# Attention with a gated expert layer on one core: which steps carry the projections of the next head

## The chip, the cores and the metric

The kernel runs on one core of one Trainium2 chip. The metric is the device time of one execution in microseconds. Before the change it is 1436.41 us, the median of 3 runs (1434.98 to 1440.17).

## The reference, cut to what matters

The input is x, 2048 tokens of 128 channels. It is normalised, and two branches are computed: attention with 16 heads of 64 channels, and a mixture of experts whose result, after a silu, multiplies the attention's output channel by channel. The sum with x is returned. The part that the change touches is the attention:

```python
xn = layernorm(x)
q, k, v = split(xn @ w_qkv.T)                 # 16 heads of 64
q = q * cos + rotate_half(q) * sin + fenc     # the same for k
dots = einsum('bhid,bhjd->bhij', q, k) * 64 ** -0.5
out = einsum('bhij,bhjd->bhid', softmax(dots), v)
s = out @ w_out.T + b_out
return x + s * silu(experts(xn))
```

## The kernel before

**Stages.** Until about 240 us the kernel normalises x, computes the experts and prepares head 0. The attention fills the time from there to about 1420 us, and a short tail stores the result. Every factor is held as a high and a low half of 16 bits.

**Units and steps.** A head is worked through in four units of 512 queries, and a unit in eight steps of 256 keys, so a head has 32 steps, numbered 0 to 31 here (`sl` in the code), and the whole attention has 512. Heads come in pairs: the first of a pair is called even here, the second odd. All engines run through the same steps, each with its own lead:

- TensorE (PE) in step L computes the scores of step L + 3 (L591 and L592, two tiles of 128 keys by 512 queries, tile 1 first and then tile 0) and the probabilities times v of step L (L615, L617, L618, 24 small matmuls).
- ScalarE (ACT) turns the scores into 16 bit probabilities (L750) and takes them again in full precision, for the part that POOL handles (L758) and for the part that DVE handles (L761).
- DVE subtracts the 16 bit probabilities from the full ones for tile 0 (`low_probs`, L1019), POOL does so for tile 1 (L1143). From step 16 of a head on, POOL does both tiles of every odd step.
- The two buffers of the scores alternate. The scores of tile 0 of step L + 3 can only be written when DVE's `low_probs` of step L + 1 has read that buffer (`pl_dve`).

**Work beside the steps.** The function `items` lists for every step the extra work. Each item is a piece of PE work into one of three banks of `ps_a` (`aux`), which DVE (or ACT for one kind) then reads; a bank is free again after that (`aux_free`). The kinds are:

- `max`: two matmuls in nearly every step for an upper bound of a later unit's scores (L427), each reduced by DVE (L915).
- `turn_max`: in step 2 of every unit, steps 2, 10, 18 and 26 of a head. PE turns the maxima (L431); DVE reduces them first (L1014) and then writes two rows (L922, L924), and SyncE (SP) moves these by DMA into the operand of the scores of the next unit.
- `proj`: four times a head, at the steps in `PROJ_AT`. PE projects 512 tokens to q and k of the next head with three matmuls (L405 to L407); DVE multiplies the result by cos and by sin (L930, L932, the turns `turn1` and `turn2`); SP swaps rows with four DMAs (L337); POOL adds fenc and sums (L1130, L1132, `rope_add`) at the steps in `ADD_AT`; ACT takes the high half one step later (L694, `high_part`), and POOL the low half two steps later (L1106, `low_part`). `turn1` and `turn2` have two buffers each, so the turns of chunk c wait for `low_part` of chunk c - 2 (`lo_done`).
- `v`: four times a head, at steps 15, 17, 21 and 23.
- `turn_o` and `out_proj`: the finished 512 queries of a pair of heads are turned and multiplied by w_out, at steps 12 and 14, 20 and 22, 28 and 30 of odd heads, and at steps 4 and 6 of the even head that follows. DVE adds the product to the sum (L942).

PE runs an item of the third or fourth place in the midst of the 24 small matmuls of its step. DVE works through a step in the order first `max`, `low_probs`, second `max`, then the other items, so that what a `proj` adds stands ahead of the `low_probs` of the following step:

```python
for n, it in enumerate(work):
    aux(it, k, g, hn, False, 1 - hd % 2)
    k += 1
    if n == 0 and not (last and Ln >= PAIR_STEPS):
        low_probs(Ln, g)
```

POOL's order in a step is `low_probs`, `rope_add`, `low_part`, then in step 2 of a unit `normalise` (L1149), whose result `turn_o` needs two steps later at steps 4 and 12 and so on. On ACT, `take_sums` (L773) reads the finished sums of a unit in its step 7, between L750 and L758. Fifteen heads carry four `proj` each for the next one.

Of the kernel before, what the change touches and what calls it, by code (L numbers as in the profile page):

```python
# [48 lines left out]
MOVES_REST = 6  # L49
MAX_AT = 2  # L50

PROJ_AT = (0, 2, 6, 8)
ADD_AT = (3, 5, 9, 11)
V_AT = (15, 17, 21, 23)
NV = len(V_AT)
VT = NT // NV
# [23 lines left out]
def items(U, s, last):  # L80
# [9 lines left out]
    if not (last and a == 1):  # L90
        for kind, steps in (("proj", PROJ_AT), ("v", V_AT)):
            if sl in steps:
# [47 lines left out]
def program(nc, x, w_head, wqkv_all, wf, bf, four, cos, sin, w_out, b_out, rw, rb, w1, b1, w2, b2, sb2,  # L140
            expand, eye, out):
    ctx = ExitStack()
    with ctx:
# [519 lines left out]
        def _(act):  # L663
# [20 lines left out]
            def high_part(c, hn, first):  # L684

                if c == 0 and not first:

                    act.wait_ge(moved_max[0], DMA * MOVES_MAX * hn)
                    if hn > 1:
                        act.wait_ge(moved_max[1], DMA * MOVES_MAX * (hn - 1))  # L690
                        act.wait_ge(moved_max[2], DMA * MOVES_MAX * (hn - 1))
                    act.wait_ge(moved_rest, DMA * (2 + MOVES_REST * (hn - 1)))
                act.wait_ge(rope_sum, 4 * hn + c + 1)
                nc.scalar.activation(qk_hi[:, c * 512:(c + 1) * 512], turn1[:, c % 2, :], ACT.Copy).then_inc(hi_done, 1)  # L694
# [85 lines left out]
            def unit(U, g, k, last):  # L780
                for s in range(STEPS):
# [11 lines left out]
                    sl = STEPS * (U % NQ) + s  # L793
                    if sl - 1 in ADD_AT and not (last and U // NQ == 1):
                        high_part(ADD_AT.index(sl - 1), U // NQ + 1 + 2 * g, False)
                    if sl == SPLIT_AT and not last:
# [289 lines left out]
        def _(pool):  # L1086
# [17 lines left out]
            def low_part(c, hn):  # L1104
                pool.wait_ge(hi_done, 4 * hn + c + 1)
                G.tensor_tensor(qk_lo[:, c * 512:(c + 1) * 512], turn1[:, c % 2, :],  # L1106
                                qk_hi[:, c * 512:(c + 1) * 512], ALU.subtract).then_inc(lo_done, 1)
# [19 lines left out]
            def rope_add(c, hn):  # L1127

                pool.wait_ge(swap_done[c % 2], 4 * DMA * (2 * hn + c // 2 + 1))
                G.tensor_tensor(swapped[:, c % 2, :], swapped[:, c % 2, :], fenc[:, c * 512:(c + 1) * 512], ALU.add).then_inc(rope_a, 1)  # L1130
                pool.wait_ge(rope_a, 4 * hn + c + 1)
                G.tensor_tensor(turn1[:, c % 2, :], turn1[:, c % 2, :], swapped[:, c % 2, :], ALU.add).then_inc(rope_sum, 1)  # L1132
# [20 lines left out]
            def unit(U, g, k, last):  # L1153
# [3 lines left out]
                for s in range(STEPS):  # L1157
# [5 lines left out]
                    for it in items(U, s, last):  # L1163
                        k += 1
                    if prep and sl in ADD_AT:
                        rope_add(ADD_AT.index(sl), hn)
                    if prep and sl - 2 in ADD_AT:
                        low_part(ADD_AT.index(sl - 2), hn)
                    if sl == SPLIT_AT + 1 and not last:
# [71 lines left out]
```

## Time and profile before

| | us |
|---|---|
| median of 3 runs | 1436.41 |
| the profiled execution, its own time | 1436.87 |
| its span, first to last instruction | 1435.1 |
| PE busy | 1364.1 (95%) |
| DVE busy | 1244.4 (87%) |
| ACT busy | 1166.8 (81%) |
| POOL busy | 1114.8 (78%) |

Busy time counts from the start to the end of each instruction. On DVE and PE the next instruction starts before the one ahead has ended, so in what follows the spacing of starts tells how long an engine is held, and the idle time in brackets tells what it waited for. PEld is the loading of weights on TensorE, which runs ahead of the matmul that it belongs to. The granted clock of TensorE is 1.0 of full speed from 243 us to 1407 us.

### The profile page before, as it was taken

How to read it: one execution, taken by the hardware profiler on the slowest of the kernel's cores; microseconds unless marked ns; L12 is line 12 of the kernel's file. 1: busy time of each engine (PE TensorE's matmuls, PEld its weight loads, DVE VectorE, ACT ScalarE, POOL GpSimd, SP SyncE). 2: the span in 40 equal slices, each digit the busy share in tenths (PEclk: the TensorE clock that was granted, in tenths of full speed). 3: DMA queues.
4: the chain of work that ended last, by engine and by line, in shares of the span. 5: the costliest groups of instructions: out<-in, count | busy, mean ns of one | idle time of the engine just before them, and what ended most of it. 6: DMA issues, size and time to landing. Idle time of an engine off the chain costs nothing.

```text
span 1435.1 us, 42154 instructions
## 1 busy us (share of the span) xinstructions
PE 1364.1 (95%) x17520; PEld 904.2 (63%) x17520; DVE 1244.4 (87%) x2262; ACT 1166.8 (81%) x1846; POOL 1114.8 (78%) x993
## 2 busy tenths in 40 slices
PE   7879968999999999999999999999999999999997
PEld 5658733666666666666665666566666666666665
DVE  6757878999898989898989889988989899989883
ACT  4623415999899898988898889898998899999986
POOL 2657753979797978888788879887989797979766
PEclk8999977999999999999999999999999999999998
DMA  7000020202030302020111212120202020203101
GB/s 250 3 0 1 16 62 15 66 17 64 9 72 10 67 6 62 20 60 21 39 44 33 47 26 56 24 57 17 65 17 64 17 66 16 65 9 68 33 2 31
DMA packets 45903, 57.94 MB, mean 40 GB/s; under 512 B 10960, under 2 KB 30064, under 8 KB 44912
## 3 DMA queue, kind: packets, MB, share of 16 engines
q1 hardware_dynamic: 45712, 55.25, 16.3%
q8 instruction: 138, 2.26, 0.7%
q14 instruction: 53, 0.43, 0.1%
HBM read 12.09 MB, written 1.05 MB: 9 GB/s over the span
## 4 chain that ended last, share of the span: by engine, by line
PE 67%; DVE 13%; ACT 8%; POOL 5%; issue 4%; DMA 2%; SPq 1%; POOLq 0%; DVEq 0%; ACTq 0%
PE ps_s L591 12%; PE ps_s L592 11%; PE ps_a L427 11%; PE ps_o L618 6%; PE ps_o L617 6%; PE ps_o L615 6%; DVE max_p L915 4%; ACT ph L750 3%; DVE pl L1019 2%; PE ps_a L450 2%; DVE turn L930 2%; ACT pf L758 2%; DVE turn L932 2%; ACT ps_s L761 2%; PE ps_h L405 1%
## 5 line engine op out<-in xcount | busy, mean ns | idle before, releaser
L1143 POOL TENSOR_TENSOR pl<-pf,ph 128x512 f16<-128x512 f32 x640 | 731.8, 1159 | 206.6 <-ACT pf L758 204.2
L915 DVE TENSOR_REDUCE max_p<-ps_a 128x1 f32<-128x512 f32 x1024 | 687.9, 684 | 81.4 <-PE ps_a L427 71.1
L750 ACT ACTIVATE ph<-ps_s 128x1024 f16<-128x1024 f32 x512 | 529.4, 1034 | 116.2 <-PE ps_s L592 114.1
L617 PE MATMUL ps_o<-v,ph 128*128 128x64 f16 x4096 | 449.0, 193 | 0.0
L615 PE MATMUL ps_o<-v,ph 128*128 128x65 f16 x4096 | 448.4, 192 | 0.1
L618 PE MATMUL ps_o<-v,pl 128*128 128x65 f16 x4096 | 447.2, 192 | 0.0
L615 PEld LDWEIGHTS ps_o<-v,ph 128*128 128x128 f16 x4096 | 380.1, 97 | 68.0 <-ACT o_raw L773 0.6
L617 PEld LDWEIGHTS ps_o<-v,ph 128*128 128x128 f16 x4096 | 376.2, 96 | 69.8 <-issue 0.3
L591 PE MATMUL ps_s<-qm,km 128*128 128x512 f16 x1024 | 388.6, 380 | 20.2 <-DVE pl L1019 17.4
L427 PE MATMUL ps_a<-km,qm 128*128 128x512 f16 x1024 | 392.1, 385 | 4.5 <-DMA km<-qk_hi 3.7
L592 PE MATMUL ps_s<-qm,km 66*128 66x512 f16 x1024 | 390.3, 381 | 0.0
L618 PEld LDWEIGHTS ps_o<-v,pl 128*128 128x128 f16 x4096 | 377.5, 98 | 0.0
L758 ACT ACTIVATE pf<-ps_s 128x512 f32<-128x512 f32 x640 | 373.2, 609 | 0.0
L1019 DVE TENSOR_TENSOR pl<-ps_s,ph 128x512 f16<-128x512 f32 x384 | 261.8, 682 | 22.1 <-ACT ps_s L761 17.7
L761 ACT ACTIVATE ps_s<-ps_s 128x512 f32<-128x512 f32 x384 | 238.7, 622 | 0.0
L427 PEld LDWEIGHTS ps_a<-km,qm 128*128 128x128 f16 x1024 | 101.0, 99 | 138.5 <-DVE max_p L915 9.7
L591 PEld LDWEIGHTS ps_s<-qm,km 128*128 128x128 f16 x1024 | 99.4, 97 | 107.0 <-DVE pl L1019 54.6
L1093 POOL TENSOR_TENSOR hid_lo<-hid,hid_hi 128x512 fp32r<-128x512 f32 x80 | 107.8, 1354 | 50.6 <-DVE hid_hi L962 34.8
L592 PEld LDWEIGHTS ps_s<-qm,km 66*128 66x128 f16 x1024 | 99.0, 97 | 51.8 <-issue 0.6
L701 ACT ACTIVATE hid<-ps_h,b_sb 128x512 f32<-128x512 f32 x80 | 54.8, 688 | 78.8 <-PE ps_h L407 73.9
L1130 POOL TENSOR_TENSOR swapped<-swapped,fenc 128x512 f32<-128x512 f32 x60 | 76.2, 1270 | 5.1 <-DMA swapped<-turn 5.0
L1132 POOL TENSOR_TENSOR turn<-turn,swapped 128x512 f32<-128x512 f32 x60 | 76.0, 1267 | 4.7
(152 smaller groups left out, 1474.1 us busy)
## 6 DMA issues: line engine op xcount, KB each, us to landing
swapped<-turn SPq DMA_DIRECT2D x256, 64.0 KB, 2.1
qm<-qk_hi SPq DMA_DIRECT2D x30, 128.0 KB, 2.4
km<-qk_hi SPq DMA_DIRECT2D x30, 128.0 KB, 2.4
qm<-qk_hi SPq DMA_DIRECT2D x60, 64.0 KB, 2.1
km<-qk_hi SPq DMA_DIRECT2D x60, 64.0 KB, 2.0
w_sb<-w SPq DMA_DIRECT2D x2, 1280.0 KB, 7.4
qm<-max_r SPq DMA_DIRECT2D x128, 1.0 KB
qm<-qk_lo SPq DMA_DIRECT2D x15, 128.0 KB, 2.4
```

Of the source, the lines that this page charges most:

```text
L427: last = mm(dst, qm1[a][:, q0:q0 + P], km1[a][:, kc * 512:(kc + 1) * 512], start=True, stop=True)
L591: mm(dst, km1[a][:, kt], qm1[a][:, q], start=True, stop=False)
L592: last = mm(dst, km2[a][0:DH + 2, kt], qm2[a][0:DH + 2, q], start=False, stop=True)
L615: mm(dst[:, 0:OW], ph[:, L % 4, c], v_sb[a][:, kt, 0:OW], start=(kt == 0 and qt == 0), stop=False, skip_group_check=True)
L617: mm(dst[:, 0:DH], ph[:, L % 4, c], v_sb[a][:, kt, VW - DH:VW], start=False, stop=False, skip_group_check=True)
L618: last = mm(dst[:, 0:OW], pl[:, L % 4, c], v_sb[a][:, kt, 0:OW], start=False, stop=(kt == NT - 1), skip_group_check=True)
L750: nc.scalar.activation(ph[:, L % 4, :].rearrange("p (i q) -> p i q", i=2), ps_s[:, L % 2, :, :], ACT.Exp, scale=SCALE)\
L758: nc.scalar.activation(pf[:, n % PF, :], ps_s[:, L % 2, i, :], ACT.Exp, scale=SCALE).then_inc(exp_pool, 1)
L761: nc.scalar.activation(ps_s[:, L % 2, 0, :], ps_s[:, L % 2, 0, :], ACT.Exp, scale=SCALE).then_inc(exp_dve, 1)
L915: V.tensor_reduce(max_p[:, U % 2, qt, kc:kc + 1], src, AX.X, ALU.max).then_inc(aux_free, 1)
L1019: V.tensor_tensor(pl[:, L % 4, 0:QC], ps_s[:, L % 2, 0, :], ph[:, L % 4, 0:QC], ALU.subtract).then_inc(pl_dve, 1)
L1143: G.tensor_tensor(pl[:, L % 4, c], pf[:, n % PF, :], ph[:, L % 4, c], ALU.subtract).then_inc(pl_pool, 1)
```

## The change

Two tables of numbers are written anew, and nothing else:

```diff
-PROJ_AT = (0, 2, 6, 8)
-ADD_AT = (3, 5, 9, 11)
+PROJ_AT = (0, 3, 7, 9)
+ADD_AT = (3, 6, 10, 12)
```

The projection of chunk 0 stays where it was, with its sum at step 3. Those of chunks 1, 2 and 3 go one step later, with their `rope_add` (steps 6, 10, 12), `high_part` (7, 11, 13) and `low_part` (8, 12, 14). No instruction is added or taken away on any engine, and the order of SP's DMAs stays as it was.

On DVE, steps 2 and 3 of a head. Before (`max_p`: the reductions of `max`; `max_r`: the two rows of `turn_max`; `turn`: the two turns of a projection; `pl`: `low_probs`):

```order
L915 TENSOR_REDUCE max_p<-ps_a 128x1
L1019 TENSOR_TENSOR pl<-ps_s,ph 128x512
L915 TENSOR_REDUCE max_p<-ps_a 128x1
L922 TENSOR_SCALAR max_r<-ps_a 4x128
L924 SCALAR_TENSOR_TENSOR max_r<-ps_a,max_r 4x128
L930 SCALAR_TENSOR_TENSOR turn<-ps_a,rope_scale,cos_sb 128x512
L932 SCALAR_TENSOR_TENSOR turn<-ps_a,rope_scale,sin_sb 128x512
L915 TENSOR_REDUCE max_p<-ps_a 128x1
L1019 TENSOR_TENSOR pl<-ps_s,ph 128x512
```

With the change:

```order
L915 TENSOR_REDUCE max_p<-ps_a 128x1
L1019 TENSOR_TENSOR pl<-ps_s,ph 128x512
L915 TENSOR_REDUCE max_p<-ps_a 128x1
L922 TENSOR_SCALAR max_r<-ps_a 4x128
L924 SCALAR_TENSOR_TENSOR max_r<-ps_a,max_r 4x128
L915 TENSOR_REDUCE max_p<-ps_a 128x1
L1019 TENSOR_TENSOR pl<-ps_s,ph 128x512
L915 TENSOR_REDUCE max_p<-ps_a 128x1
L930 SCALAR_TENSOR_TENSOR turn<-ps_a,rope_scale,cos_sb 128x512
L932 SCALAR_TENSOR_TENSOR turn<-ps_a,rope_scale,sin_sb 128x512
L915 TENSOR_REDUCE max_p<-ps_a 128x1
```

The two turns now follow the second `max` of step 3 instead of the rows `max_r` of step 2, and one `low_probs` (the row with `pl`) stands between the rows and the turns, where both stood ahead of it before.

On POOL, from step 8 or 9 to step 12 of a head (`swapped` and `turn`: the two instructions of `rope_add`; `qk_lo`: `low_part`; `o_sb`: `normalise`). Before:

```order
L1143 TENSOR_TENSOR pl<-pf,ph 128x512 x2
L1130 TENSOR_TENSOR swapped<-swapped,fenc 128x512
L1132 TENSOR_TENSOR turn<-turn,swapped 128x512
L1143 TENSOR_TENSOR pl<-pf,ph 128x512
L1149 TENSOR_TENSOR o_sb<-o_raw,o_rec 128x4x64
L1143 TENSOR_TENSOR pl<-pf,ph 128x512
L1130 TENSOR_TENSOR swapped<-swapped,fenc 128x512
L1132 TENSOR_TENSOR turn<-turn,swapped 128x512
L1106 TENSOR_TENSOR qk_lo<-turn,qk_hi 128x512
```

With the change:

```order
L1143 TENSOR_TENSOR pl<-pf,ph 128x512 x2
L1130 TENSOR_TENSOR swapped<-swapped,fenc 128x512
L1132 TENSOR_TENSOR turn<-turn,swapped 128x512
L1149 TENSOR_TENSOR o_sb<-o_raw,o_rec 128x4x64
L1143 TENSOR_TENSOR pl<-pf,ph 128x512 x2
L1130 TENSOR_TENSOR swapped<-swapped,fenc 128x512
L1132 TENSOR_TENSOR turn<-turn,swapped 128x512
L1106 TENSOR_TENSOR qk_lo<-turn,qk_hi 128x512
L1143 TENSOR_TENSOR pl<-pf,ph 128x512 x2
```

The sum of chunk 2 has moved by one step, from step 9 to step 10, and now stands right ahead of `normalise` in that step, with no `low_probs` between them.

## Rows read from the trace of the kernel before

**Rows 1.** Page, part 4: share of the chain that ended last, by engine.

```profile
PE 67%; DVE 13%; ACT 8%; POOL 5%; issue 4%; DMA 2%; SPq 1%; POOLq 0%; DVEq 0%; ACTq 0%
```

**Rows 2.** Waits, 243 to 1407 us: who waited for whom, total us, times, longest us.

```profile
PEld ps_s L591 <- DVE pl L1019: 49.1, 84, 2.2
...
DVE turn L930 <- POOL qk_lo L1106: 9.8, 15, 1.1
```

**Rows 3.** Stretches of steps 0 to 14, odd and even head: us, busy time by engine, clock, DMA.

```profile
458.49:495.76 37.27, 35.88 (x484) 22.48 (x481) 35.13 (x64) 33.34 (x55) 32.13 (x30) 1.00 0.25 56
385.71:421.93 36.22, 35.74 (x482) 22.32 (x479) 34.62 (x63) 32.25 (x53) 30.38 (x27) 1.00 0.25 56
```

**Rows 4.** Stretches of single steps of the odd head: step 5, 6, 10 and 12, same columns.

```profile
471.15:473.18 2.03, 2.03 (x37) 1.31 (x34) 2.03 (x4) 2.03 (x5) 1.27 (x3) 1.00 0.22 48
473.18:475.86 2.68, 2.68 (x40) 1.60 (x37) 2.40 (x5) 2.68 (x5) 2.60 (x3) 1.00 0.00 0
483.67:486.20 2.53, 2.50 (x38) 1.52 (x35) 2.53 (x7) 2.31 (x5) 2.45 (x3) 1.00 0.35 81
488.23:490.73 2.50, 2.50 (x40) 1.76 (x37) 2.50 (x5) 2.50 (x5) 2.42 (x3) 1.00 0.25 52
```

**Rows 5.** PE, order of time, odd head: start, duration, line, tiles, idle before.

```profile
471.59 0.38 PE L427 MATMUL ps_a<-km,qm 128*128 128x512 f16 x1
...
471.81 0.38 PE L591 MATMUL ps_s<-qm,km 128*128 128x512 f16 x1
...
478.41 0.39 PE L427 MATMUL ps_a<-km,qm 128*128 128x512 f16 x1
...
479.61 0.39 PE L591 MATMUL ps_s<-qm,km 128*128 128x512 f16 x1 [0.81 <-DVE pl L1019]
```

**Rows 6.** PE weight loads (PEld): first three of an even head, last three of an odd.

```profile
391.16 0.10 PEld L591 LDWEIGHTS ps_s<-qm,km 128*128 128x128 f16 x1 [0.43 <-DVE pl L1019]
...
396.77 0.10 PEld L591 LDWEIGHTS ps_s<-qm,km 128*128 128x128 f16 x1 [0.92 <-DVE pl L1019]
...
407.29 0.10 PEld L591 LDWEIGHTS ps_s<-qm,km 128*128 128x128 f16 x1 [0.53 <-DVE pl L1019]
...
464.15 0.10 PEld L591 LDWEIGHTS ps_s<-qm,km 128*128 128x128 f16 x1 [0.63 <-DVE pl L1019]
...
469.75 0.10 PEld L591 LDWEIGHTS ps_s<-qm,km 128*128 128x128 f16 x1 [0.92 <-DVE pl L1019]
...
484.50 0.10 PEld L591 LDWEIGHTS ps_s<-qm,km 128*128 128x128 f16 x1 [0.52 <-DVE pl L1019]
```

**Rows 7.** DVE in order of time, odd head, steps 1 to 3 and 7.

```profile
464.01 0.68 DVE L915 TENSOR_REDUCE max_p<-ps_a 128x1 f32<-128x512 f32 x1
...
464.61 0.17 DVE L1024 RECIPROCAL o_rec<-o_raw 128x4 f32<-128x4 f32 x1
...
464.81 0.68 DVE L915 TENSOR_REDUCE max_p<-ps_a 128x1 f32<-128x512 f32 x1
...
466.61 0.27 DVE L922 TENSOR_SCALAR max_r<-ps_a 4x128 f16<-4x128 f32 x1
...
467.12 0.73 DVE L930 SCALAR_TENSOR_TENSOR turn<-ps_a,rope_scale,cos_sb 128x512 f32<-128x512 f32 x1
...
468.43 0.67 DVE L915 TENSOR_REDUCE max_p<-ps_a 128x1 f32<-128x512 f32 x1
...
476.94 0.75 DVE L930 SCALAR_TENSOR_TENSOR turn<-ps_a,rope_scale,cos_sb 128x512 f32<-128x512 f32 x1 [0.79 <-POOL qk_lo L1106]
```

**Rows 8.** POOL in order of time, odd head, step 5.

```profile
473.11 1.27 POOL L1130 TENSOR_TENSOR swapped<-swapped,fenc 128x512 f32<-128x512 f32 x1
...
475.68 1.16 POOL L1106 TENSOR_TENSOR qk_lo<-turn,qk_hi 128x512 f16<-128x512 f32 x1
...
476.80 1.16 POOL L1143 TENSOR_TENSOR pl<-pf,ph 128x512 f16<-128x512 f32 x1
```

## The prediction

> **What bounds the kernel now.** The chain of work that ended last lies on PE for two thirds [rows 1], so I asked where PE waits in the attention. The view of waits has one large wait of PE in it: the weight load of the scores of tile 0 waits for DVE's `low_probs` [rows 2]. DVE itself waits for POOL's `low_part` before the turns of a projection, 9.8 us in 15 times, once in each head that prepares another. Both lie in the first half of a head. The stretch of steps 0 to 14 takes 37.27 us in an odd head and 36.22 in an even one [rows 3], though both give PE the same items.
>
> What a step should take is seen where nothing waits [rows 4]: 2.03 us for a step with its two `max` (step 5), 2.68 with a projection (step 6), so a projection costs PE 0.65; step 12 with `turn_o` takes 2.50, so 0.47 for that. Step 10 takes 2.53 with `turn_max`; 0.19 of it is a stall, by the next paragraph, which leaves 2.34.
>
> The stalls are read at the second L591 of a step. Matmuls of 512 columns follow each other in 0.22 us [rows 5], from the first L427 to the L591 behind it; in step 8 it is 1.20, so 0.98 is stall. A load normally starts one matmul ahead, so a load that waited shows 0.33 us (two spacings less its 0.10 and 0.01) more than the stall. The loads [rows 6] then give: odd head 0.30 in step 2, 0.59 in step 4, 0.19 in step 10; even head 0.10 in step 2, 0.59 in step 4, 0.20 in step 8, and step 10 I take as in the odd. Sums: **2.06 us for an odd head, 1.08 for an even one**. The difference of 0.98 fits the 1.05 between the two stretches.
>
> **Why it stalls where it does.** DVE's starts [rows 7] are 0.60 us apart for a reduction or a `low_probs`, so 1.80 a step against PE's 2.03. The two turns hold DVE for 1.31 (467.12 to 468.43), the two rows of `turn_max` for 0.51 (466.61 to 467.12), the reciprocal and the first reduction for the maxima for 0.20 (464.61 to 464.81). I keep a lag: the end of `low_probs` less the moment at which PE wants the buffer. Above zero it is a stall, and starts again from zero. A projection in step s puts its turns between the `low_probs` of s and of s + 1: DVE needs 3.11 there while PE takes 2.03, so the lag grows by 1.08 into step s + 2.
>
> This sum gives the old stalls back. After the stall of step 2 the lag is 0; into step 3, DVE 2.00 against PE 2.99: -0.99; into step 4, DVE 1.80 + 0.51 + 1.31 = 3.62 against 2.03: +0.60. The row says 0.59. After step 8: -0.88 into step 9, +1.08 into step 10: 0.20, the row says 0.19. In step 8 the 0.79 that DVE waited for `qk_lo` [rows 7] is the bulk of the 0.98. POOL had the two instructions of `rope_add` of chunk 1 ahead of the `low_part` of chunk 0 in step 5, 2.57 us [rows 8]. In an even head `out_proj` makes step 6 longer for PE and hides most of this.
>
> **The change, part by part.**
>
> *Chunk 0* stays, and so does its stall in step 2: 0.30 and 0.10.
>
> *Chunk 1 from step 2 to 3.* Into step 3: 2.00 - 2.34 = -0.34. Into step 4: 1.80 + 0.51 - 2.68, lag -0.71. Into step 5: +1.08, so 0.37 in an odd head, in place of 0.59. In an even head step 4 is longer for PE by `turn_o`: 0.37 - 0.47 = -0.10, no stall.
>
> *Chunk 2 from step 6 to 7.* Its turns now come two steps after `low_part` of chunk 0 (step 5) instead of one, and `rope_add` of chunk 1 has gone to step 6, behind it. The wait of 0.79 goes. Lag in the odd head: -0.23, -0.46, then 1.80 - 2.68 into step 8: -1.34; +1.08 into step 9: -0.26, no stall. In the even head PE now has `out_proj` in step 6 and the projection in step 7, so DVE has more room still: none either.
>
> *Chunk 3 from step 8 to 9.* Into step 10: -0.88, lag -1.14. Its turns fall between the `low_probs` of steps 9 and 10 together with the 0.20: 3.31 - 2.34 = +0.97, lag -0.17. Then the rows of `turn_max`: 2.31 - 2.03 = +0.28, lag 0.11 in step 12. So the projection has left the steps of `turn_max` on PE, but on DVE its turns still run into step 10, and a small stall comes in step 12, odd and even.
>
> *What is unseen.* Three things have no row. (a) `take_sums` on ACT waits for the end of PE's step 7, now 0.65 later by the projection in it, and holds back the next `low_probs`; the lag of -0.26 in step 9 is the room. (b) POOL: `rope_add` of chunk 2 now stands in step 10 with `normalise`. From its `low_probs` of step 10 to that of step 13 POOL has four of 1.12 (475.68 to 476.80 in [rows 8]), two sums of 2.57, a `low_part` of 1.12 and `normalise`, half as many elements, so about 0.6: 11.3 us, and starts 0.2 to 0.6 after PE's step 10. PE wants the last one in the middle of step 15, 2.34 + 4 x 2.03 + 1.68 = 12.1 after it (six matmuls of 0.22 and half of what is left of 2.03). That holds by 0.2 to 0.6 in an even head, by more in an odd one. (c) The DMAs of the rows of step 10, which PE wants at step 13, have one stall less before that. A gain is excluded, for these are waits that are not there now; from above each is bounded by about 0.3 a head, what the moved stalls measure. I take 0.1 a head for all of them, near the lower end, since by the sums above each still just fits.
>
> *SP's queue* keeps its order; the four DMAs of a swap follow the turns, with three steps up to `rope_add` as before. ACT's `high_part` goes along one step later, 7, 11 and 13; two of its new steps lie beside or behind a projection that lengthens PE's step.
>
> **The sum.** Odd head: 0.30 + 0.37 + 0.11 + 0.1 = 0.9 in place of 2.06, gain 1.2. Even head: 0.10 + 0.11 + 0.1 = 0.3 in place of 1.08, gain 0.8. Head 0, even but with no `turn_o` or `out_proj` of a pair ahead, goes like an odd one: 1.2. 7 x 1.2 + 7 x 0.8 + 1.2 = **15.2 us**. Against the profiled execution's 1436.9 us (0.5 above the median of the runs) that is **1421.7 us**. With (a) to (c) at nothing and no stall in step 12 it is 1418.5. With (a) at 0.3 in fifteen heads and (b) in seven, less the 1.5 counted, it is 5.1 more, 1427; (c) at its full size would need the stall of step 12 gone. The forecast's own range is **1418 to 1427**.
>
> **The rivals.**
>
> *All of it goes* (1412.9 us, 7%): 7 x 2.06 + 7 x 1.08 + 2.0 = 24.0 us. Steps 2 and 5 speak against it: nothing there takes the 3.11 off DVE.
>
> *Only the wait for POOL goes* (1430.7 us, 9%): the rest turns up two steps after each new projection as it did before. Step 8 then stalls for 0.20 instead of 0.98, in eight heads: 6.2 us. For it: any late ACT or POOL in steps 9 to 15 gives some back. Against it: the sum that gave 0.60 and 0.20 gives 0.37 and 0.11 now.
>
> *No change* (1436.9 us, 4%): DVE is the bound by its busy time. In the odd stretch it is busy 35.13 of 37.27 us [rows 3], and three instructions of 0.68 make 2.04 a step, more than PE's 2.03; then moving turns about wins nothing. The spacing of 0.60 [rows 7] speaks against it: with it DVE has room in every plain step, and PE's work, 37.27 - 2.06 = 35.2, is more than DVE's. The Trainium skill, page Perfetto Trace Analysis, section Identifying the Most-Contended Engine, would have occupancy as the measure of how near VectorE is to its limit, which makes this rival; its section Optimizing Scalar/DVE Operations says that a profiled latency holds the write acknowledgement, which overlaps the next instruction, and the 0.60 against 0.68 agrees with that.
>
> *The wait for `qk_lo` comes back, at chunk 3* (1439.7 us, 3%): `low_part` of chunk 1 is in step 8, the turns of chunk 3 in step 9, one step apart as before. I reckon POOL's sum of chunk 1 from 1.3 after PE's step 6, the `low_part` done 2.57 + 3 x 1.12 later, at 7.2; DVE comes to the turns at 2 x 2.03 + 2 x 2.68 + 0.2 = 9.6. It decides from 2.4 of lateness on. With 3.6, through a late swap or a late `high_part`, DVE waits 1.2 and so does PE, in fifteen heads: 18 us, more than the gain, 3 us slower.
>
> **Chances.** Forecast 77%, the rivals 7, 9, 4 and 3%. About 0.5% (7.2 us, so 1429.7) is what a measurement of this kernel can tell from no change. Faster by more: 77 + 7 and a third of the 9, 87%. Within: 6 + 4, 10%. Slower by more: 3%; its own price of 2.8 us lies inside that bound, but a wait long enough to bring it may well be longer, so I leave it there. The range 1415 to 1430 leaves out the no change, the slower one, half of the third case and most of the first rival, some 16%.
>
> **What would show it.** Right: DVE's waits for `qk_lo` before L930 gone from the view of waits; no stall at the second L591 of step 8; about 0.37 in step 5 of odd heads and none in even ones; a stall of 0.1 in step 12; stretches of steps 0 to 14 at 36.1 and 35.4 us. Wrong: PE waiting for POOL's L1143 in steps 14 to 17, a wait for the rows' DMA at step 13, a wait of 0.6 in step 5, or stretches of 36.9 and more.

## The result and the profile after

| | us |
|---|---|
| before, median of 8 runs | 1436.23 (1434.98 to 1440.17) |
| the changed kernel, median of 8 runs | 1428.77 (1424.12 to 1433.11) |
| ratio, with its 95% interval | 0.994 (0.9927 to 0.9953) |
| the profiled execution, its own time, before and after | 1436.87 and 1427.99 |

The change makes the kernel faster, by 7.5 us in the medians and 8.9 us between the two profiled executions, where 15.2 was forecast. The direction was right, and 1428.77 us lies in the outer range of 1415 to 1430, but 1.8 us above the forecast's own range of 1418 to 1427: only half of the gain is there. As a number it is nearer to the rival in which only the wait for POOL goes (1430.7) than to the forecast (1421.7).

Page of the changed kernel: the span, part 1 and the chain of part 4.

```profile
span 1426.1 us, 42154 instructions
...
PE 1364.4 (96%) x17520; PEld 904.3 (63%) x17520; DVE 1243.3 (87%) x2262; ACT 1168.0 (82%) x1846; POOL 1116.3 (78%) x993
...
PE 71%; DVE 12%; ACT 9%; issue 5%; DMA 1%; SPq 1%; POOL 1%; POOLq 0%; DVEq 0%
```

The engines do the same work in less time. In the chain POOL has gone from 5% [rows 1] to 1%, and ACT has gone up from 8 to 9.

The stretch of the first 15 heads of the changed kernel (us, busy time by engine, clock, DMA):

```profile
237.93:1349.19 1111.26, 1103.71 (x15758) 719.74 (x15757) 1016.30 (x1829) 1015.04 (x1616) 939.73 (x853) 1.00 0.18 40
```

Before, the same stretch took 1120.01 us (235.92 to 1355.93), so the heads won 8.75 us, at the full clock in both. What stands ahead of them took 2.0 us longer (237.93 against 235.92), and the last head with the tail 2.3 us less. In the tail the granted clock was 0.96 of full speed in the last 26 us against 0.85 in the last 28 before; ahead of the heads, in the first 120 us, it was 0.84 against 0.87. None of this hangs on the change's steps, so the comparison goes by the heads: from step 0 of head 0 to step 0 of head 15, called the fifteen heads below.

Stretches of steps 0 to 14 of the changed kernel, odd and even head, as in [rows 3], then even head step 4 and odd head steps 10 and 11:

```profile
458.56:494.98 36.42, 35.83 (x484) 22.45 (x481) 34.98 (x64) 33.36 (x54) 31.24 (x29) 1.00 0.25 54
386.02:422.07 36.05, 35.79 (x485) 22.60 (x482) 34.88 (x63) 32.12 (x53) 29.16 (x26) 1.00 0.25 55
395.84:398.53 2.69, 2.69 (x41) 1.83 (x38) 2.69 (x5) 2.02 (x5) 2.61 (x3) 1.00 0.00 0
482.42:485.17 2.75, 2.49 (x39) 1.67 (x36) 2.75 (x8) 2.66 (x6) 2.00 (x3) 1.00 0.02 5
485.17:487.35 2.18, 2.18 (x37) 1.17 (x34) 2.15 (x5) 1.43 (x3) 2.10 (x3) 1.00 0.40 90
```

The odd stretch has gone from 37.27 to 36.42 us, forecast 36.1; the even one from 36.22 to 36.05, forecast 35.4. The three single steps hold most of what is missing: by the prices of the prediction they should take 2.50, 2.34 and 2.03 us, and take 2.69, 2.75 and 2.18.

The changed kernel's waits from 243 to 1400 us, as in [rows 2]:

```profile
PEld ps_s L591 <- DVE pl L1019: 32.1, 78, 2.2
ACT o_raw L773 <- PE ps_o L618: 14.3, 37, 0.6
DVE pl L1019 <- ACT ps_s L761: 12.1, 37, 3.2
PEld ps_a L427 <- DVE max_p L915: 8.3, 22, 0.5
...
PEld ps_a L431 <- DVE turn L932: 5.3, 15, 0.4
...
PE ps_a L431 <- DVE max_n L1014: 3.9, 15, 0.3
```

The wait of DVE's L930 for POOL's L1106, 9.8 us before, has no row any more, and that of the scores for `low_probs` is down from 49.1 to 32.1. In their place ACT's `take_sums` waits longer for PE (6.9 us in 24 times before), the first `max` waits for its bank (2.1 us in 14 times before), and two rows of 15 times are new, one for each head that prepares another: PE's `turn_max` (L431) waits for DVE.

Loads of L591 that waited for `low_probs` in the changed kernel (PEld), as in [rows 6]: even head step 2, then odd head steps 2, 5 and 12:

```profile
391.46 0.10 PEld L591 LDWEIGHTS ps_s<-qm,km 128*128 128x128 f16 x1 [0.43 <-DVE pl L1019]
...
464.21 0.10 PEld L591 LDWEIGHTS ps_s<-qm,km 128*128 128x128 f16 x1 [0.64 <-DVE pl L1019]
...
471.61 0.10 PEld L591 LDWEIGHTS ps_s<-qm,km 128*128 128x128 f16 x1 [0.68 <-DVE pl L1019]
...
488.08 0.10 PEld L591 LDWEIGHTS ps_s<-qm,km 128*128 128x128 f16 x1 [0.42 <-DVE pl L1019]
```

Less the 0.33 that a load which waits shows in any case, the stalls are 0.10 in the even head and 0.31, 0.35 and 0.09 in the odd. Step 12 of the even head takes 0.11 more than a plain step, as the odd one's does beside its `turn_o`, and step 5 of the even head has no stall. The forecast had 0.10, 0 and 0.11 for the even head and 0.30, 0.37 and 0.11 for the odd: within 0.02.

What was not forecast lies in steps 8 to 10. ACT in order of time, odd head:

```profile
476.32 1.02 ACT L750 ACTIVATE ph<-ps_s 128x1024 f16<-128x1024 f32 x1
477.91 0.39 ACT L773 ACTIVATE o_raw<-ps_o 128x260 f32<-128x260 f32 x1 [0.56 <-PE ps_o L618]
478.19 0.59 ACT L758 ACTIVATE pf<-ps_s 128x512 f32<-128x512 f32 x1
...
479.19 0.62 ACT L694 ACTIVATE qk_hi<-turn 128x512 f16<-128x512 f32 x1
479.70 1.02 ACT L750 ACTIVATE ph<-ps_s 128x1024 f16<-128x1024 f32 x1
...
481.08 0.62 ACT L761 ACTIVATE ps_s<-ps_s 128x512 f32<-128x512 f32 x1
```

DVE in order of time, the same head:

```profile
480.21 1.27 DVE L915 TENSOR_REDUCE max_p<-ps_a 128x1 f32<-128x512 f32 x2
481.73 0.69 DVE L1019 TENSOR_TENSOR pl<-ps_s,ph 128x512 f16<-128x512 f32 x1 [0.25 <-ACT ps_s L761]
482.34 0.68 DVE L915 TENSOR_REDUCE max_p<-ps_a 128x1 f32<-128x512 f32 x1
482.94 0.74 DVE L930 SCALAR_TENSOR_TENSOR turn<-ps_a,rope_scale,cos_sb 128x512 f32<-128x512 f32 x1
483.60 0.74 DVE L932 SCALAR_TENSOR_TENSOR turn<-ps_a,rope_scale,sin_sb 128x512 f32<-128x512 f32 x1
484.26 0.17 DVE L1024 RECIPROCAL o_rec<-o_raw 128x4 f32<-128x4 f32 x1
484.37 0.17 DVE L1014 TENSOR_REDUCE max_n<-max_p 128x4 f32<-128x16 f32 x1
```

PE's `turn_max` in step 10 of that head:

```profile
484.24 0.19 PE L618 MATMUL ps_o<-v,pl 128*128 128x65 f16 x1
484.69 0.46 PE L431 MATMUL ps_a<-eye_sb,max_n 128*128 128x128 f32 x2 [0.26 <-DVE max_n L1014]
```

Read backwards: PE's small matmuls follow each other in 0.03 us, but L431 starts 0.45 after the one ahead of it, so 0.42 is a stall. It started 0.15 after `max_n` had ended, and `max_n` stands behind the two turns of chunk 3, 1.31 us of DVE. These began late because the `low_probs` at 481.73 started 1.52 after the two reductions that begin at 480.21 and not 1.20: 0.32 was lost to ACT, whose L761 of 481.08 ended at 481.70. And ACT was late for two reasons: `take_sums` (477.91) waited 0.56 for the last small matmul of PE's step 7, and the high half of chunk 1 (L694, 479.19) has come into the same step and took 0.51 more. The exponentials behind both had to stand in line.

### The profile page after: what moved, and what is told of

Its sections match the earlier page's. It is cut to its first block, busy times and chain, and to the rows that moved or that the text cites. A ratio compares the mean times of both kernels' runs of the same rounds, so it can differ in the third digit from the quotient of the medians.

```text
span 1426.1 us, 42154 instructions
## 1 busy us (share of the span) xinstructions
PE 1364.4 (96%) x17520; PEld 904.3 (63%) x17520; DVE 1243.3 (87%) x2262; ACT 1168.0 (82%) x1846; POOL 1116.3 (78%) x993
## 4 chain that ended last, share of the span: by engine, by line
PE 71%; DVE 12%; ACT 9%; issue 5%; DMA 1%; SPq 1%; POOL 1%; POOLq 0%; DVEq 0%
PE ps_s L591 12%; PE ps_a L427 12%; PE ps_s L592 12%; PE ps_o L618 7%; PE ps_o L617 7%; PE ps_o L615 6%; DVE max_p L915 4%; ACT ph L750 3%; ACT ps_s L761 3%; PE ps_a L450 2%; ACT pf L758 2%; DVE turn L932 1%; DVE pl L1019 1%; DVE turn L930 1%; PE ps_a L431 1%
## 5 line engine op out<-in xcount | busy, mean ns | idle before, releaser
L1143 POOL TENSOR_TENSOR pl<-pf,ph 128x512 f16<-128x512 f32 x640 | 732.6, 1162 | 193.6 <-ACT pf L758 191.2
L915 DVE TENSOR_REDUCE max_p<-ps_a 128x1 f32<-128x512 f32 x1024 | 687.6, 683 | 82.8 <-PE ps_a L427 71.5
L750 ACT ACTIVATE ph<-ps_s 128x1024 f16<-128x1024 f32 x512 | 529.9, 1035 | 99.7 <-PE ps_s L592 96.0
L591 PE MATMUL ps_s<-qm,km 128*128 128x512 f16 x1024 | 388.6, 379 | 7.9 <-DVE pl L1019 5.4
L592 PE MATMUL ps_s<-qm,km 66*128 66x512 f16 x1024 | 390.3, 381 | 0.0
L758 ACT ACTIVATE pf<-ps_s 128x512 f32<-128x512 f32 x640 | 373.7, 610 | 0.0
L1019 DVE TENSOR_TENSOR pl<-ps_s,ph 128x512 f16<-128x512 f32 x384 | 261.3, 680 | 20.9 <-ACT ps_s L761 18.6
L761 ACT ACTIVATE ps_s<-ps_s 128x512 f32<-128x512 f32 x384 | 238.6, 621 | 0.0
L591 PEld LDWEIGHTS ps_s<-qm,km 128*128 128x128 f16 x1024 | 99.4, 97 | 91.5 <-DVE pl L1019 37.0
L592 PEld LDWEIGHTS ps_s<-qm,km 66*128 66x128 f16 x1024 | 99.0, 97 | 53.0 <-issue 1.1
L1132 POOL TENSOR_TENSOR turn<-turn,swapped 128x512 f32<-128x512 f32 x60 | 76.2, 1270 | 4.7
```

The source lines that it names most:

```text
L591: mm(dst, km1[a][:, kt], qm1[a][:, q], start=True, stop=False)
L592: last = mm(dst, km2[a][0:DH + 2, kt], qm2[a][0:DH + 2, q], start=False, stop=True)
L750: nc.scalar.activation(ph[:, L % 4, :].rearrange("p (i q) -> p i q", i=2), ps_s[:, L % 2, :, :], ACT.Exp, scale=SCALE)\
L758: nc.scalar.activation(pf[:, n % PF, :], ps_s[:, L % 2, i, :], ACT.Exp, scale=SCALE).then_inc(exp_pool, 1)
L761: nc.scalar.activation(ps_s[:, L % 2, 0, :], ps_s[:, L % 2, 0, :], ACT.Exp, scale=SCALE).then_inc(exp_dve, 1)
L915: V.tensor_reduce(max_p[:, U % 2, qt, kc:kc + 1], src, AX.X, ALU.max).then_inc(aux_free, 1)
```

## The experiments

Eight kernels ran, in two batches. Beside the first the kernel before took 1438.6 us (18 runs), beside the second 1439.34 (9 runs). The time from step 0 to step 16 is PE's, from the first matmul of the scores in a step, the median over the odd heads (1 to 13) and over the even heads (2 to 14) of the profiled run. The last column is the fifteen heads of that run. The stretches ahead of them and behind them run the same work in all these kernels and still differ: the attention began at 234.9 us in one profiled run and at 240.7 in another. So a difference of 1 or 2 us is read from the last column, one execution each, and not from the medians.

| | median us | ratio and interval | odd | even | fifteen heads |
|---|---|---|---|---|---|
| before | | | 39.65 | 38.61 | 1120.01 |
| the change | 1428.77 | 0.9940 (0.9927 to 0.9953) | 38.81 | 38.42 | 1111.26 |
| e1, `low_part` ahead of `rope_add` | 1432.81 | 0.9961 (0.9945 to 0.9977) | 38.75 | 38.98 | 1115.37 |
| e2, `max_n` ahead of the turns | 1429.18 | 0.9939 (0.9920 to 0.9959) | 38.93 | 38.56 | 1113.09 |
| e3, chunk 3 at step 11 | 1437.57 | 0.9991 (0.9979 to 1.0003) | 38.39 | 38.19 | 1116.85 |
| e4, chunk 1 back at step 2 | 1428.00 | 0.9929 (0.9909 to 0.9950) | 38.81 | 38.49 | 1111.74 |
| e5, `take_sums` later on ACT | 1424.18 | 0.9896 (0.9883 to 0.9910) | 38.46 | 38.08 | 1106.09 |
| e6, e4 and e5 together | 1428.93 | 0.9934 (0.9919 to 0.9949) | 38.86 | 38.49 | 1111.95 |
| e7, as e1, in step 5 alone | 1427.25 | 0.9921 (0.9908 to 0.9933) | 38.77 | 38.27 | 1109.77 |
| e8, chunk 2 at step 6 | 1428.71 | 0.9931 (0.9917 to 0.9944) | 38.80 | 38.43 | 1111.17 |

### e1: the kernel before, with POOL's `low_part` ahead of `rope_add`

```diff
-                    if prep and sl in ADD_AT:
-                        rope_add(ADD_AT.index(sl), hn)
                     if prep and sl - 2 in ADD_AT:
                         low_part(ADD_AT.index(sl - 2), hn)
+                    if prep and sl in ADD_AT:
+                        rope_add(ADD_AT.index(sl), hn)
```

> The kernel before with one thing of the change alone: in POOL's program low_part stands ahead of rope_add, so in step 5 the low half of chunk 0 no longer waits behind the sum of chunk 1. Theory (DVE's wait for qk_lo makes the stall of step 8): the wait of L930 for L1106 goes, the stall of step 8 falls from 0.98 to about 0.2 in odd heads and from 0.20 to 0 in even ones, all other steps as before; 8 x 0.87 + 7 x 0.2 = 8.4 us less, about 1428. Rival (the wait is only the visible end of a lag that DVE has anyway): step 8 keeps 0.6 or more, under 4 us.

Stretches of steps: odd head step 8, even head step 15.

```profile
477.63:480.50 2.87, 2.85 (x40) 1.53 (x37) 2.87 (x6) 2.87 (x6) 2.87 (x4) 1.00 0.39 88
...
421.17:424.12 2.95, 2.56 (x44) 1.59 (x44) 2.49 (x5) 2.95 (x5) 2.95 (x4) 1.00 0.49 105
```

With the projections at their old steps, the order of two instructions of POOL alone takes step 8 of an odd head from 3.76 us to 2.87, and of an even one from 2.88 to 2.68: the stall that the prediction put down to POOL is POOL's. But it costs something at another place. ACT and DVE in the even head, ahead of step 15:

```profile
419.08 0.63 ACT L694 ACTIVATE qk_hi<-turn 128x512 f16<-128x512 f32 x1 [0.86 <-POOL turn L1132]
```

```profile
421.63 0.69 DVE L1019 TENSOR_TENSOR pl<-ps_s,ph 128x512 f16<-128x512 f32 x1 [1.10 <-ACT ps_s L761]
```

The sum of chunk 3 (L1132) now stands behind a `low_part`, ACT's high half waits for it, and the exponentials wait behind the high half: step 15 takes 2.95 instead of 2.38. So the even heads lose 0.37 where the odd ones win 0.90, and the time falls by 5.8 us where 8.4 was expected.

### e2: the change, with `max_n` reduced ahead of the turns

```diff
-                    if s == MAX_AT and not (last and U + 1 >= UNITS):
-                        combine_max(U + 1, g, k)
...
                             low_probs(Ln, g)
+                        if n == 1 and s == MAX_AT - 1 and not (last and U + 1 >= UNITS):
+                            combine_max(U + 1, g, k)
```

> The changed kernel with the reduction of the maxima (L1014) moved up on DVE, ahead of the turns of chunk 3. The new wait of step 10 (0.41, on max_n and the bank) has two readings. Theory (DVE is the bound through steps 9 to 12, and holds PE back by way of the three banks): step 10 gets shorter by about 0.2, from 2.75 to 2.55, and step 11 longer by the same, from 2.17 to 2.37, because the second max of step 11 waits for the bank that the second max of step 10 used; the time stays within 1 us of the change. Rival (it is only the order on DVE, max_n behind the turns): step 10 gets shorter by 0.2 to 0.4 and nothing comes back, 3 to 6 us less than the change.

Step 11 of the odd head, step 10 taking 2.69 us:

```profile
485.31:487.61 2.30, 2.30 (x36) 1.14 (x33) 2.27 (x6) 1.50 (x3) 2.22 (x3) 1.00 0.38 86
```

L431 no longer waits for `max_n`, but then for its bank, which the turns still hold (4.3 and 2.5 us in 15 times each, all for L932). Step 10 wins 0.06 and step 11 gives back 0.12, and the fifteen heads take 1.8 us more than with the change. `max_n` was only the name at the end of the wait; what is late is DVE as a whole.

### e3: the change, with chunk 3 at step 11

```diff
-PROJ_AT = (0, 3, 7, 9)
-ADD_AT = (3, 6, 10, 12)
+PROJ_AT = (0, 3, 7, 11)
+ADD_AT = (3, 6, 10, 14)
...
-                    if qc == 1 and s == MAX_AT and not (last and a == 1):
+                    if qc == 1 and s == MAX_AT + 1 and not (last and a == 1):
```

The last line moves SP's DMAs of the finished halves behind the swap of chunk 3, since in SP's queue they would else stand ahead of it and wait for a `low_part` that needs this swap.

> The changed kernel with chunk 3 projected in step 11 instead of 9 and summed in step 14 (SP's wait for the move of the finished rows goes from step 10 to 11, since it would stand ahead of the swap otherwise). Theory (what the change lost is the meeting of the turns of chunk 3 with turn_max on DVE): the stalls of steps 10 and 11 (0.56 a head) and the 0.09 of step 12 go, step 12 of odd heads gets a bank wait of about 0.18 before turn_o; odd heads 0.8 us of stalls, even ones 0.3; 8 to 9 us less than the change, about 1420. Rival (the moved operands come too late for the maxima of the next head): PE waits for the moves at steps 18 and 19, up to 3 us a head, and the time is the change's or more.

Step 10 of the odd head, and step 19 of the even head:

```profile
486.22:488.62 2.40, 2.40 (x38) 1.52 (x35) 2.40 (x6) 2.40 (x4) 1.65 (x2) 1.00 0.15 34
...
434.64:437.66 3.02, 2.18 (x36) 1.24 (x33) 2.04 (x5) 2.78 (x6) 3.02 (x5) 1.00 0.45 96
```

PE in that step 19:

```profile
436.73 0.38 PE L427 MATMUL ps_a<-km,qm 128*128 128x512 f16 x1 [0.84 <-DMA km<-qk_hi]
```

Both sides came true. Away from `turn_max`, chunk 3 leaves step 10 at 2.40 instead of 2.75, and the first 16 steps win 0.42 and 0.23 us against the change. But the halves reach the operands too late: PE waits for that DMA 9 times, 8.2 us in all, and the gain is gone, and more (ratio 0.9991; the fifteen heads take 5.6 us more than with the change).

Step 13 of the even heads came out 0.35 longer too. Its second L591:

```profile
422.10 0.10 PEld L591 LDWEIGHTS ps_s<-qm,km 128*128 128x128 f16 x1 [0.68 <-DVE pl L1019]
```

Less 0.33 that is a stall of 0.35 for `low_probs`, two steps after the projection, as the prediction's lag has it: the same as step 5 shows after chunk 1 at step 3 (0.68 too), only that there `turn_o` in step 4 hides it in the even heads, and here `turn_o` in step 12 hides it in the odd ones. So chunk 3 at step 9 pays at `turn_max`, and at step 11 by the operands; no place but 8, 9 and 11 was run.

### e4: the change, with chunk 1 back at step 2

```diff
-PROJ_AT = (0, 3, 7, 9)
-ADD_AT = (3, 6, 10, 12)
+PROJ_AT = (0, 2, 7, 9)
+ADD_AT = (3, 5, 10, 12)
```

> The changed kernel with chunk 1 back in step 2 and its sum in step 5. Theory: the stall of 0.59 is back in step 4 of every head, in place of 0.35 in step 5 of odd heads and of 0.19 before turn_o in even ones, the rest as in the change: 8 x 0.24 + 7 x 0.40 = 4.7 us more than the change, 1433 to 1434. Rival (DVE makes up for it by step 10, where it is the bound anyway): steps 10 to 12 get shorter in turn, and the time is the change's.

Step 10 of the odd head:

```profile
483.38:485.83 2.45, 2.45 (x38) 1.67 (x35) 2.45 (x7) 1.78 (x4) 2.24 (x2) 1.00 0.03 8
```

My expectation failed. The stall of 0.59 is back in step 4 (2.63 us), and yet the time is that of the change: in an odd head step 4 loses 0.60 and step 9 0.08, while step 5 wins 0.36 and step 10 takes 2.45 instead of 2.75. What links chunk 1 with step 10 is ACT: chunk 1's high half is now in step 6 and not in step 7 beside `take_sums`, and the exponentials behind `take_sums` follow it without a gap. That gave the theory of ACT, and the next two runs were made for it.

### e5: the change, with `take_sums` behind the exponentials in step 7

```diff
                     sums = (lambda: take_sums(U + 1, g)) if s == STEPS - 1 else None
+                    late = U % NQ == 0 and s == STEPS - 1
                     if not (last and L + LEAD >= PAIR_STEPS):
-                        exp_step(L + LEAD, g, sums)
+                        exp_step(L + LEAD, g, None if late else sums)
+                        if late:
+                            sums()
```

> The changed kernel with one instruction moved on ACT: in step 7 the copy of the finished sums (L773), which waits for the end of PE's step, goes behind the three exponentials instead of between them. Theory (the wait of 0.41 for max_n in step 10 comes from ACT: in step 7 it stands still until PE has done a step made 0.65 longer by the projection, then takes the high half of chunk 1, so the exponential that low_probs of step 9 needs is 0.33 late and the turns with it): DVE's gap of 0.33 before L1019 in step 9 goes, step 10 falls from 2.75 to about 2.42, all else stays; 15 x 0.33 = 5 us less than the change, 1424. Rival (DVE is the bound there anyway): step 10 stays above 2.65 or step 11 grows, and the time stays the change's.

Stretches: steps 10 and 11 of the odd head, steps 0 to 14 of the odd and of the even head.

```profile
481.66:484.07 2.41, 2.41 (x38) 1.67 (x35) 2.41 (x7) 1.74 (x4) 2.21 (x2) 1.00 0.03 7
484.07:486.24 2.17, 2.17 (x36) 1.15 (x33) 2.14 (x5) 1.76 (x3) 2.09 (x4) 1.00 0.41 91
457.80:493.88 36.08, 35.76 (x484) 22.45 (x481) 34.90 (x64) 33.34 (x54) 30.80 (x29) 1.00 0.24 54
385.61:421.31 35.70, 35.70 (x484) 22.58 (x481) 34.79 (x63) 32.09 (x53) 29.53 (x27) 1.00 0.25 55
```

ACT in step 7 and DVE in step 9 of the odd head (on DVE, L918 and L1022 are the L915 and L1019 of before):

```profile
476.96 0.61 ACT L761 ACTIVATE ps_s<-ps_s 128x512 f32<-128x512 f32 x1
477.48 0.39 ACT L773 ACTIVATE o_raw<-ps_o 128x260 f32<-128x260 f32 x1
```

```profile
479.45 1.28 DVE L918 TENSOR_REDUCE max_p<-ps_a 128x1 f32<-128x512 f32 x2
480.65 0.68 DVE L1022 TENSOR_TENSOR pl<-ps_s,ph 128x512 f16<-128x512 f32 x1
```

One instruction of 0.39 us moved two places down ACT's queue, behind exponentials that could start 0.95 earlier without it. It no longer waits, the `low_probs` follows the reductions after 1.20 us without a gap, step 10 takes 2.41 us instead of 2.75, and both rows of 15 times of L431's waits for DVE are gone. The fifteen heads take 5.2 us less than with the change. The kernel takes 1424.18 us, 1.0% less than before, and is the best of all versions here; e8, whose heads go as those of the change do, took 1428.71 in the same batch, 4.5 us more.

### e6: e5 with chunk 1 back at step 2

The diff is that of e4 and e5 together.

> e4 (chunk 1 back in step 2) with the same instruction moved on ACT. Theory (e4 cost nothing because with chunk 1's high half in step 6 ACT was not late, which hid the stall of 0.59 against that of 0.41): here step 10 has little left to win, 0.1 at most, so this run stays within 2 us of e4, near 1427, and is 3 to 5 us slower than e5. Rival (moving chunk 1 is worth nothing in itself): it is as fast as e5.

Its ratio is that of e4, and it is 4.7 us slower than e5. With ACT out of the way, chunk 1 at step 3 is worth 0.41 us in an even head (38.49 against 38.08). The odd heads don't tell it as cleanly, since the late `take_sums` has a price there, in step 8:

```profile
476.74 0.10 PEld L615 LDWEIGHTS ps_o<-v,ph 128*128 128x128 f16 x1 [0.67 <-ACT o_raw L773]
```

PE wants to overwrite the sums before ACT has taken them; this costs 0.36 us. PE's step 7 carries the projection in both tables, so that is not the difference. ACT is: with chunk 1 at step 2 its high half (L694, at 473.84) stands right ahead of the exponentials of step 7, and `take_sums` behind them starts 1.15 us after PE's step 8 has begun (476.25 against 475.10), where in e5 it is 0.53 (477.48 against 476.95). The move of e5 fits the change's table and not that of e4.

### e7: the kernel before, with `low_part` ahead in step 5 alone

```diff
+                    if prep and sl == 5:
+                        low_part(0, hn)
                     if prep and sl in ADD_AT:
                         rope_add(ADD_AT.index(sl), hn)
-                    if prep and sl - 2 in ADD_AT:
+                    if prep and sl - 2 in ADD_AT[1:]:
```

> The kernel before with low_part ahead of rope_add in step 5 only, and not in step 11 as in e1. Theory (in e1 the other place cost 0.1 to 0.7 us in even heads: ACT waits up to 0.9 for the sum of chunk 3, and low_probs of steps 14 and 15 comes late): steps 14 and 15 of even heads are back at 2.03 and 2.38, step 8 stays at 2.87 and 2.68, the sum of steps 0 to 15 is 38.75 in odd and about 38.35 in even heads; 2 to 5 us less than e1, about the change's time or 1 to 2 below. Rival (the gap of steps 14 and 15 has another source): they stay as in e1 and so does the time.

Step 8 of the odd head, and step 15 of the even head:

```profile
478.44:481.32 2.88, 2.85 (x39) 1.52 (x36) 2.88 (x6) 2.88 (x6) 2.88 (x4) 1.00 0.39 88
422.55:424.93 2.38, 2.38 (x49) 1.66 (x46) 2.38 (x5) 2.38 (x4) 2.38 (x3) 1.00 0.46 99
```

The gain of e1 is there, its loss in step 15 is not. At 0.9921 (0.9908 to 0.9933) it is no worse than the whole change, and its fifteen heads take 1109.77 us against the change's 1111.26: what the change won, one `low_part` moved in POOL's order wins too, with every projection at its old step.

### e8: the change, with chunk 2 back at step 6 and `low_part` ahead in step 5

```diff
-PROJ_AT = (0, 3, 7, 9)
-ADD_AT = (3, 6, 10, 12)
+PROJ_AT = (0, 3, 6, 9)
+ADD_AT = (3, 6, 9, 12)
```

POOL's lines are those of e7; with chunk 1's `rope_add` in step 6 they change nothing here.

> The changed kernel with chunk 2 back in step 6, the step of the out-projection, and its sum in step 9 (chunks 1 and 3 as changed). Theory (what chunk 2 gained came from POOL's order, since the sum of chunk 1 is in step 6 now, and not from the step that it shares): no wait for qk_lo and no stall above 0.1 in step 8; ACT's step 7 has no longer PE step to wait for, but is still 0.65 behind, so step 10 stays near 2.65; the time is within 2 us of the change. Rival (sharing the step with the out-projection costs something): even heads get longer by 0.3 or more, odd ones not.

It takes as long as the change, and so do its heads (38.80 and 38.43). That chunk 2 shares step 6 with `out_proj` costs nothing that the median of a head shows. What ended the wait for POOL is that chunk 1's `rope_add` left step 5.

It also says more on ACT. PE's step 7 has no projection here, and `take_sums` does not wait. ACT in steps 6 and 7 of the odd head:

```profile
475.52 1.02 ACT L750 ACTIVATE ph<-ps_s 128x1024 f16<-128x1024 f32 x1 [0.68 <-PE ps_s L592]
476.46 0.39 ACT L773 ACTIVATE o_raw<-ps_o 128x260 f32<-128x260 f32 x1
```

Yet step 10 takes 2.75 us and L431 waits as in the change (5.3 and 3.9 us, 15 times each). ACT now waits 0.68 one instruction earlier, for scores that PE writes late because the projection is in step 6, and `take_sums` starts 4.90 us after the start of PE's step 6, in e8 (471.56) as in the change (473.00) and in the kernel before (478.08 after 473.18). Step 7 ends at the same distance, 4.70, whichever of steps 6 and 7 holds the projection. So the projection in step 7 is not what made ACT late. What e8 and the change share, and the kernel before and e4 do not, is the high half of chunk 1 in step 7.

## Why the prediction was right, and where it fell short

**The stall of step 8: right, and too small.** The wait for `qk_lo` went, in the change as in e1, e7 and e8, and e1 and e7 do it by another means. But as a rival by itself it had been priced at 6.2 us, and e7, which takes away nothing else, wins 10.2 in the fifteen heads. The even heads win 0.34 each (0.20 in step 8, 0.09 in step 10), and heads 8 and 10 of the kernel before, where DVE waited for `qk_lo` 1.1 and 0.6 us, win another 0.75 and 0.3. The whole change wins 8.75. So the moves of the projections, which the forecast counted with some 9 of its 15.2 us, brought nothing on balance. Against e7, an odd head of the change wins 0.24 in steps 4 and 5 and 0.20 in step 8, and loses 0.22 in step 10, 0.15 in step 11 and 0.11 in step 12. That the time still fell into the outer range is in part luck: the wait for POOL was worth more than its price, and made up for some of what the moves did not bring.

**The lag of DVE: right, term by term.** Steps 2, 5 and 12 were to stall for 0.30, 0.37 and 0.11 us in an odd head and for 0.10, 0 and 0.11 in an even one; the rows say 0.31, 0.35, 0.09 and 0.10, 0, 0.09. Steps 4 and 8 were to have none at their L591, and have none there. The prediction took the spacing of starts for what DVE can do, where the busy time would have had no change; the Trainium skill, page Perfetto Trace Analysis, section Optimizing Scalar/DVE Operations, has the write acknowledgement overlap the next instruction, and the trace after agrees again as far as the overlap goes: 0.60 us apart at 0.68 each.

**"What is unseen", (a): the step that failed.** It named the right place, `take_sums` in step 7 and the next `low_probs`, and gave it 0.1 us a head beside (b) and (c), because "the lag of -0.26 in step 9 is the room". Two errors are in that. First, the cause and its size: `take_sums` was to come 0.65 later by the projection in step 7, but it starts at the same distance from step 6 as before (e8). What came new is the high half of chunk 1 in the same step ("ACT's `high_part` goes along one step later" stood there with no cost), 0.51 of ACT's time, and DVE's `low_probs` of step 9 slipped by 0.32. Second, the room was measured to PE's next L591 and there alone. It was enough for that: step 9 has no stall. But DVE's queue goes on with the turns of chunk 3, the reciprocal and `max_n`, and PE's `turn_max` waits for the last of these. Step 4 of the even heads shows the same error once more (0.19, below). The sum for chunk 3 had the turns run into step 10 (3.31 us against 2.34), and asked only what that does to `low_probs` two rows on, not to L431, which waits in the middle of step 10 itself.

**What it cost.** Step 10 takes 0.41 longer than the 2.34 reckoned, step 11 0.15 longer (the second `max` waits for its bank: its matmul starts 0.35 after the one ahead, from 486.04 to 486.39, and not 0.22), in 15 heads: 8.4 us. Seven even heads have 0.19 more in step 4, where `turn_o` needs the bank that the turns of chunk 1 read. PE and DVE of the changed kernel there:

```profile
397.47 0.19 PE L618 MATMUL ps_o<-v,pl 128*128 128x65 f16 x1
397.67 0.44 PE L445 MATMUL ps_a<-eye_sb,o_sb 128*128 128x128 f32 x2
```

```profile
396.88 0.73 DVE L932 SCALAR_TENSOR_TENSOR turn<-ps_a,rope_scale,sin_sb 128x512 f32<-128x512 f32 x1
```

L445 starts 0.06 after L932 has ended (396.88 + 0.73), 0.17 later than the spacing of 0.03 would have it. So an odd head stalls for 1.3 us instead of 0.9 and an even one for 0.94 instead of 0.3; with head 0, which won 0.86 and not 1.2, that takes 7.6 off the 15.2 and leaves 7.6. The rest to the measured 8.75 us are single heads (heads 8 and 10 were 0.75 and 0.3 longer before, by the wait for POOL; head 6 is 0.4 longer after, in step 12) and terms a few hundredths of a us too small.

**Which part is whose.** e5 shows ACT's: 0.34 a head in step 10 (0.35 and 0.34 in the sums of the odd and even heads), 5 us in 15. With it gone the fifteen heads take 13.9 us less than before, near the 15.2 of the forecast. It leaves the 0.15 of step 11, which is gone in e3, and so is chunk 3's, and in step 10 some 0.07 (2.41 instead of 2.34). There L431 starts 0.11 behind the matmul ahead of it and again 0.15 after the end of `max_n`, so DVE is still a little late with the turns. e3 has 2.40 too, but by another stall: its L431 starts at once (0.02), and it is the second L591 of step 10 that starts 0.49 after L592 (486.93 and 486.44) and not 0.43, its load having waited 0.39 for the same late `low_probs`.

**(b) and (c): right.** The waits have no row of PE for POOL's L1143, and PE waited for the DMA of the rows once, 0.3 us (head 6). The rival at which `low_part` of chunk 1 holds up chunk 3 is refuted: DVE came to the turns of chunk 3 without a wait for POOL.

**What stays open.** The runs of the change lie further apart than those of before (9 us against 5). The profiled runs show the fifteen heads of two kernels with the same stalls (the change and e8) within 0.1 us, and the stretch ahead of them anywhere from 234.9 to 240.7 us, so the scatter is more likely there than in the heads; no run shows it for one kernel alone. Two things were not run: the high half of chunk 1 moved alone on ACT, and e5's move in e8's table, where `take_sums` does not wait.

## What to carry to other kernels

When a piece of work is moved, follow every queue that carries a part of it, and ask at each for all that stands behind it up to the next thing that another engine waits for; a lag that has room at one wait may have none at the next. An instruction that waits in an in-order queue can be put behind those whose input is ready: that one move added half of what the change itself had won. But ask first who waits for it in turn, for in e6 the same move gave 0.36 us a head back. And before an order of work is searched with a table of steps, look for the one wait that most of the gain would come from: it may be had without moving anything else.

## What the runs showed of the hardware

A delay on ACT reached PE three steps later through a third engine. `take_sums` waited 0.56 us for PE's step 7, DVE's `low_probs` of step 9 waited 0.25, PE's L431 in step 10 stalled for 0.42, while ACT was busy for 82% of the span and DVE for 87%. The Trainium skill, page Perfetto Trace Analysis, section Tensor Engine Instruction (MATMUL, LD_WEIGHTS), says that ScalarE, VectorE and GpSimd run strictly first in, first out; the trace agrees, with L758 behind L773 at 478.19 although the scores that it reads had been there since L750 read them at 476.32. I had not expected so small an instruction (0.39 us, one of some fifty in the stretch) to decide over 4.5 us of the kernel.
